# Depthwise kernels as band matrices over image rows, with the 1x1 fusion behind them

## The edit

The kernels are no longer folded into dense matrices. For a channel, each column kx of a depthwise kernel becomes a 64 x 64 band matrix over image rows. The bands are written to DRAM during the first phase (two rows of copies in each step), and read back as stationary operands, two channels at a time on the diagonal of a 128 x 128 tile. Their moving operand is the two channels' images, rows on the partitions, with the 64 columns of all four batches side by side. A pair of channels takes 15 fp32 matmuls (3 + 5 + 7 taps), 48 pairs in all, and the three sums go to DRAM. All batches are normalised first, in the same block. The later blocks load the sums with channels on the partitions and apply the 1x1 fusion as 24 fp32 matmuls of 512 columns to an image. The row of blocks is then: image 0's fusion alone, three blocks with token layers and the next image's fusion, and one with token layers alone.

```diff
+    tap_dram = nc.dram_tensor("tap_bands", (C, 2 * SIDE, TAPS_ALL), FP32, kind="Internal").ap()
+    dram["band_rows"] = nc.dram_tensor("band_rows", (C, SIDE, SIDE, TAPS_ALL), FP32, kind="Internal").ap()
...
+                @block.gpsimd
+                def _(pool):
+                    pool.memset(bands, 0.0).then_inc(bands_clear, 1)
+                    pool.wait_ge(bands_clear, 1)
+                    first = 0
+                    for k, side in enumerate(SIDES):
+                        for ky in range(side):
+                            pool.tensor_copy(bands[:, SIDE - 1 + side // 2 - ky, TAP_AT[k]:TAP_AT[k] + side],
+                                             dw_taps[:, first:first + side]).then_inc(bands_set, 1)
+                            first += side
...
+                def spread_bands(row):
+
+                    sp.dma_start(dram["band_rows"][:, row, :, :].rearrange("c m j -> c (m j)"),
+                                 tap_dram[:, SIDE - 1 - row:2 * SIDE - 1 - row, :].rearrange("c m j -> c (m j)")).then_inc(bands_spread, 16)
+
+                sp.wait_ge(bands_set, sum(SIDES))
+                sp.dma_start(tap_dram.rearrange("c q j -> c (q j)"), bands.rearrange("c q j -> c (q j)")).then_inc(bands_stored, 16)
...
+                        for i in due(SPREAD_AT, at):
+                            sp.wait_ge(bands_stored, 16)
+                            spread_bands(2 * w + i)
...
+                    if n == 0:
+                        pool.wait_ge(bands_stored, 16)
...
+PAIRS = C // 2
+W_RING, I_RING, O_RING = 3, 4, 3
...
+    img_dram = nc.dram_tensor("normed_map", (C, SIDE, BATCH, SIDE), FP32, kind="Internal").ap()
+    dw_dram = nc.dram_tensor("depthwise_map", (C, SIDE, BATCH, 3, SIDE), FP32, kind="Internal").ap()
...
-        w_hi = sb("w_hi", [128, KS * KS, C], FP16)
-        w_lo = sb("w_lo", [128, KS * KS, C], FP16)
-        w_mid = sb("w_mid", [128, CARRIED, KS, C], FP16)
...
+            bands = tmp("band_w", [128, W_RING, 128, TAPS_ALL])
+            image = tmp("image", [128, I_RING, BATCH, SIDE])
+            sums = tmp("dw_sums", [128, O_RING, BATCH, 3, SIDE])
...
+                    def load_bands(p):
+                        if p >= W_RING:
+                            sp.wait_ge(conv_done, p - W_RING + 1)
+                        for a in range(2):
+                            half = slice(SIDE * a, SIDE * a + SIDE)
+                            sp.dma_start(bands[half, p % W_RING, half, :].rearrange("h m j -> h (m j)"),
+                                         dram["band_rows"][2 * p + a, :, :, :].rearrange("h m j -> h (m j)")).then_inc(bands_loaded[p % W_RING], 16)
+
+                    def load_image(p):
+                        if p >= I_RING:
+                            sp.wait_ge(conv_done, p - I_RING + 1)
+                        sp.dma_start(image[:, p % I_RING, :, :].rearrange("p b w -> p (b w)"),
+                                     img_dram[2 * p:2 * p + 2, :, :, :].rearrange("c h b w -> (c h) (b w)")).then_inc(image_loaded[p % I_RING], 16)
+
+                    for p in range(W_RING):
+                        load_bands(p)
+                    for b in range(BATCH):
+                        sp.wait_ge(x0_added, b + 1)
+                        sp.dma_start(x0_dram[:, b, :], x0[:, b % 2, :]).then_inc(x0_stored, 16)
+                        sp.wait_ge(norm_ready, b + 1)
+                        sp.dma_start(img_dram[:, :, b, :], work[:, b % 2, :].rearrange("c (h w) -> c h w", w=SIDE)).then_inc(img_stored, 16)
+                        if b + 2 < BATCH:
+                            sp.wait_ge(x0_stored, 16 * (b + 1))
+                            sp.wait_ge(img_stored, 16 * (b + 1))
+                            for tile, src, landed in fx_of(b + 2):
+                                sp.dma_start(tile, src).then_inc(landed, 16)
+                    sp.wait_ge(img_stored, 16 * BATCH)
+                    for p in range(I_RING):
+                        load_image(p)
+                    for p in range(PAIRS):
+                        if p + W_RING < PAIRS:
+                            load_bands(p + W_RING)
+                        if p + I_RING < PAIRS:
+                            load_image(p + I_RING)
+                    sp.wait_ge(x0_stored, 16 * BATCH)
...
+                    pe.wait_ge(zeroed, 1)
+                    for p in range(PAIRS):
+                        pe.wait_ge(bands_loaded[p % W_RING], 32 * (p // W_RING + 1))
+                        pe.wait_ge(image_loaded[p % I_RING], 16 * (p // I_RING + 1))
+                        if p >= 2:
+                            pe.wait_ge(evicted, p - 1)
+                        flat = convp[:, p % 2, :, :].rearrange("p e n -> p (e n)")
+                        for k, side in enumerate(SIDES):
+                            pad = side // 2
+                            into = flat[:, k * BATCH * SIDE:(k + 1) * BATCH * SIDE].rearrange("p (b w) -> p b w", b=BATCH)
+                            for i, kx in enumerate([pad] + [kx for kx in range(side) if kx != pad]):
+                                left, right = max(0, pad - kx), min(SIDE, SIDE + pad - kx)
+                                last = pe.matmul(into[:, :, left:right], bands[:, p % W_RING, :, TAP_AT[k] + kx],
+                                                 image[:, p % I_RING, :, left + kx - pad:right + kx - pad],
+                                                 start=i == 0, stop=i == side - 1)
+                        last.then_inc(conv_done, 1)
...
+                    def scale_fused(b):
+                        act.wait_ge(fx_loaded[b % 2], 32 * (b // 2 + 1))
+                        act.activation(work[:, b % 2, :], work[:, b % 2, :], ACT.Identity, scale=scale0[:, :],
+                                       bias=shift0[:, b:b + 1]).then_inc(f_scaled, 1)
+
+                    def normalise(b):
+                        act.wait_ge(gn_var, b + 1)
+                        act.activation(small[:, b, 5:6], small[:, b, 4:5], ACT.Sqrt).then_inc(gn_root, 1)
+                        act.wait_ge(gn_ready, b + 1)
+                        act.activation(work[:, b % 2, :], x0[:, b % 2, :], ACT.Identity, scale=small[:, b, 6:7],
+                                       bias=small[:, b, 7:8]).then_inc(norm_ready, 1)
...
+                    scale_fused(0)
+                    scale_fused(1)
+                    for b in range(BATCH):
+                        normalise(b)
+                        if b + 2 < BATCH:
...
+                    for p in range(PAIRS):
+                        act.wait_ge(conv_done, p + 1)
+                        if p >= O_RING:
+                            act.wait_ge(sums_stored[p % O_RING], 16 * (p // O_RING))
+                        flat = convp[:, p % 2, :, :].rearrange("p e n -> p (e n)")
+                        act.activation(sums[:, p % O_RING, :, :, :],
+                                       flat[:, 0:3 * BATCH * SIDE].rearrange("p (k b w) -> p b k w", k=3, b=BATCH),
+                                       ACT.Copy).then_inc(evicted, 1)
+                        act.wait_ge(evicted, p + 1)
+                        act.dma_start(dw_dram[2 * p:2 * p + 2, :, :, :, :].rearrange("c h b k w -> (c h) (b k w)"),
+                                      sums[:, p % O_RING, :, :, :].rearrange("p b k w -> p (b k w)")).then_inc(sums_stored[p % O_RING], 16)
...
+                    def add_residual(b):
+
+                        dve.wait_ge(f_scaled, b + 1)
+                        dve.tensor_tensor(x0[:, b % 2, :], x0[:, b % 2, :], work[:, b % 2, :], ALU.add).then_inc(x0_added, 1)
+                        dve.wait_ge(x0_added, b + 1)
+                        for c in range(CHUNKS):
+                            last = dve.bn_stats(xb_stats[:, b, c, :], x0[:, b % 2, c * CHUNK:(c + 1) * CHUNK])
+                        chain(last)
+                        dve.bn_aggr(small[:, b, 0:2], xb_stats[:, b, :, :].rearrange("p c k -> p (c k)")).then_inc(mean_ready, 1)
...
+                    for b in range(BATCH):
+                        if b == 0:
+                            add_residual(1)
+                        group_norm(b)
+                        if 2 <= b + 1 < BATCH:
+                            add_residual(b + 1)
...
-        def by_taps(dve, out, k, first, rows, cols):
-
-            v = dw[:, first:first + rows * cols].rearrange("p (y x) -> p y x", y=rows)
-            return dve.tensor_tensor(out, wf[:, k, :].unsqueeze(1).unsqueeze(1).to_broadcast([C, rows, cols, C]),
-                                     v.unsqueeze(3).to_broadcast([C, rows, cols, C]), ALU.mult)
...
+        x0_group = sb("x0_group", [C, CONV_GROUPS, GROUP_TOKENS])
+        parts = sb("dw_parts", [C, CONV_GROUPS, GROUP_ROWS, 3, SIDE])
...
                     if conv:
                         for g in range(CONV_GROUPS):
-                            if g >= 2:
-                                sp.wait_ge(x1_ready, g - 1)
```

(224 more changed lines are left out.)

325 lines of the change are left out of this document (159 added, 166 removed).

## The computation

```python
x = mamba_layer(x)         # two state-space blocks over 4096 tokens, 1x1 fusion, batch norm, + x
# layer 1: group norm, three depthwise convolutions, 1x1 fusion
v = _gn(x)                 # 32 groups of 3 channels, eps 1e-5
x3 = dwconv(v, w3) + b3    # 3x3, 'SAME', one kernel per channel
x5 = dwconv(v, w5) + b5    # 5x5
x7 = dwconv(v, w7) + b7    # 7x7
x = x + einsum("bihw,oi->bohw", concat([x3, x5, x7], 1), wf) + bf   # wf: 96 x 288
# layers 2 and 3, on tokens t of 96 channels
for layer in (2, 3):
    t = t + linear_attention(layer_norm(t))     # no softmax: q (k^T v), six heads
    t = t + quantised_mlp(layer_norm(t))        # 96 -> 384 -> 96, products in fp8, sums in fp16
```

## Where the time went without the edit

| | |
|---|---|
| median of 3 runs | 4644.95 us (4638.95 to 4647.81) |
| profiled execution, its time | 4646.58 us |
| its span | 4644.8 us |
| TensorE matmul busy | 4056.8 us (87%) |
| VectorE busy | 3446.0 us (74%) |
| ScalarE busy | 2384.2 us (51%) |
| GpSimd busy | 2699.6 us (58%), none after the first phase but clearing |
| mean granted TensorE clock | 0.947 |
| mean DMA rate | 111 GB/s |

### Profiler output for the unedited kernel

The page is one execution under the profiler, slowest core; times in us unless marked ns, Lnnn a source line. Parts: engine busy times, 40 slices in busy tenths (PEclk is TensorE's granted clock), DMA queues, the critical chain, the costliest instruction groups (busy, mean ns, idle before and its releaser), DMA issues. The chain is left out here.

```text
span 4644.8 us, 44609 instructions
## 1 busy us (share of the span) xinstructions
PE 4056.8 (87%) x13538; PEld 1774.0 (38%) x13538; DVE 3446.0 (74%) x4139; ACT 2384.2 (51%) x3937; POOL 2699.6 (58%) x2183
## 2 busy tenths in 40 slices
PE   7989999899999999999989999853989888988964
PEld 2333333333333333333333333222555655655543
DVE  4999999999999999999999999966015415324345
ACT  5666667666666667666766666622012312312223
POOL 4888988989888988898888988860000000000000
PEclk8999999999999999999999999986999999999976
DMA  3555555545555455555554554543010010000000
GB/s 93 157 152 158 152 164 154 158 150 162 158 151 157 150 166 153 159 150 163 160 151 153 160 156 152 151 137 83 7 42 18 18 43 18 18 15 4 18 0 14
DMA packets 169772, 514.01 MB, mean 111 GB/s; under 512 B 28079, under 2 KB 31858, under 8 KB 167998
## 3 DMA queue, kind: packets, MB, share of 16 engines
q1 hardware_dynamic: 140862, 460.82, 33.2%
q10 hardware_dynamic: 28672, 50.35, 4.2%
HBM read 481.42 MB, written 23.07 MB: 109 GB/s over the span
## 5 line engine op out<-in xcount | busy, mean ns | idle before, releaser
L751 POOL TENSOR_TENSOR prod<-states,c_rows 128x512 f32<-128x512 f32 x1536 | 1926.1, 1271 | 252.6 <-DVE states L683 230.0
L683 DVE TENSOR_TENSOR_SCAN states<-decay,carry,bpsum 128x512 f32<-128x512 f32 x1344 | 1682.7, 1263 | 0.0
L412 PE MATMUL ypsum<-prod,identity 128*128 128x512 f32 x3072 | 1611.9, 608 | 1.2 <-POOL prod L751 1.0
L518 ACT ACTIVATE decay<-delta,decay_rate 128x512 f32<-128x512 f32 x1344 | 934.4, 711 | 315.0 <-DVE states L683 309.5
L663 DVE TENSOR_TENSOR bpsum<-bpsum,dx 128x512 f32<-128x512 f32 x1344 | 909.4, 677 | 102.6 <-PE bpsum L405 90.5
L412 PEld LDWEIGHTS ypsum<-prod,identity 128*128 128x128 f32 x3072 | 588.2, 195 | 445.9 <-issue 288.0
L405 PE MATMUL bpsum<-b_rows,select 96*128 96x512 bf16 x1344 | 525.9, 392 | 237.2 <-DVE states L683 233.9
L1168 PE MATMUL convp<-img_hi,w_hi 96*96 96x512 f16 (+1 forms) x1568 | 484.4, 386 | 65.2 <-PEq L1571 49.0
L405 PEld LDWEIGHTS bpsum<-b_rows,select 96*128 96x128 bf16 x1344 | 130.3, 97 | 977.8 <-DVE states L683 677.7
L1529 DVE SCALAR_TENSOR_TENSOR x<-convp,unscale,x_group 96x1024 f32<-96x1024 f32 x16 | 20.5, 1278 | 407.9 <-PE convp L1168 407.9
L683 DVE TENSOR_TENSOR_SCAN states<-bpsum,carry,drive 128x512 f32<-128x512 f32 x192 | 245.0, 1276 | 85.3 <-issue 65.0
(11 more groups left out here) (218 smaller groups left out, 4726.5 us busy)
## 6 DMA issues: line engine op xcount, KB each, us to landing
c_rows<-bc_map SPq DMA_DIRECT2D x512, 512.0 KB, 3.8
c_rows<-bc_map SPq DMA_DIRECT2D x512, 256.0 KB, 4.0
b_wide<-bc_map ACTq DMA_DIRECT2D x128, 256.0 KB, 4.3
b_wide<-bc_map ACTq DMA_DIRECT2D x128, 128.0 KB, 4.5
x_in<-in_x SPq DMA_DIRECT2D x16, 384.0 KB, 6.7
fused_map<-fused SPq DMA_DIRECT2D x16, 384.0 KB, 5.5
work<-fused_map SPq DMA_DIRECT2D x4, 1536.0 KB, 10.1
x<-in_x SPq DMA_DIRECT2D x4, 1536.0 KB, 16.9
```

The costliest lines, as they stand in the source:

```text
L412: pe.matmul(ypsum[:, group % Y_BANKS, :], identity[:, :], prod[:, n % P_RING, :], start=s == 0, stop=s == STATES - 1).then_inc(summed, 1)
L518: act.activation(into, delta[k % 2][:, g, :], ACT.Exp, scale=decay_rate[:, ORDER[k][0], g, s:s + 1]).then_inc(done, 1)
L683: dve.tensor_tensor_scan(states[:, n % H_RING, :], by, add, carry[:, at, u:u + 1], ALU.mult, ALU.add).then_inc(scanned, 1)
L751: pool.tensor_tensor(prod[:, n % P_RING, :], states[:, n % H_RING, :], c_rows[:, n // C_STATES % C_RING, n % C_STATES, :], ALU.mult).then_ ...
```

## A guess before measuring

It took TensorE's dense convolution to set the pace after the first phase, on the path or beside token work: 4645 - 354 - 200 + 245 + 60 + 5 = 4401 us, predicted as 4400 us, range 4310 to 4500 us.

## Measured

Run time went down by 3.5%.

The kernel with the change takes 4482.95 us (median of 4 runs, 4480.8 to 4486.03), the kernel before in the same comparison 4643.92 us. The ratio is 0.9654, with a 95% interval of 0.9638 to 0.9671, so 161 us are gained. The profiled execution has a span of 4480.5 us.

A forecast was written before the change was run, and what follows sets the result against it.

The forecast's parts named there:

- the first phase: Opening stage, ending near 3105 us: forecast to gain copies worth 5 us.
- Image 0's block: Image 0 alone, 3200 to 3440 us: forecast to shrink from 240 to about 40 us, saving 200 us.
- the price of a band matmul: New band stage: 720 fp32 matmuls, 0.22 to about 0.4 us each, 160 to 300 us, taken as 245 us.
- the load as a question, hidden or not: Band matmul of 256 columns: 0.22 us if its weight load hides, about 0.4 us if it doesn't.
- This bound: Band stage's data movement: 1.0 MB per channel pair at 193 GB/s, 5.3 us a pair, 255 us in all.
- Preparation: Normalising four images through DRAM before the bands: 155 us against 95 us, 60 us more.
- the mixed blocks: Three blocks with token layers and convolution, 3440 to 4447 us: from 336 to 218 us each, saving 354 us.

## Looking back

### Why the prediction was right, and where it was 83 us off

**The main cause.** The kernel is faster because the dense convolution, 252 matmuls to a group of rows, leaves the three blocks that also run token layers. They fall from 338, 341 and 319 us to 209, 208 and 208 us, 373 us in all. Image 0's own dense convolution gives another 196 us. The band matmuls take back 333 us, their preparation 68 us and the first phase 4 us, so 164 us are left by the profiled spans, 161 us by the medians. That the matmuls are the cause is shown on the kernel before: with 10 of 252 matmuls of a group kept and the other work of the blocks left in, the same blocks took 238, 236 and 211 us and the kernel 4157.0 us. So 314 of the 373 us come with the dense matmuls. The forecast for these blocks was 354 us saved and 218 us each. It took the last block, which has token layers alone and lasts 198 us, as their floor and added 20 us for the fusion. They came out at 209 us, 9 us better each. From that, the blocks would give 27 us more than forecast, but the forecast had also read them 8 us too long before (1007 us for 999), so they gave 19 us more.

**Image 0's block.** The forecast let it shrink from 240 to 40 us. Its fusion took 44 us.

**The step that failed: the price of a band matmul.** The forecast priced the 720 fp32 matmuls at 245 us. They took 333 us, 0.46 us each, outside the 160 to 300 us that it gave. It took two rows of 512 columns, whose follower starts 0.86 us behind the first, for two fp32 matmuls of 0.43 us. They are one: the trace shows an fp32 matmul as two rows. In the kernel after, 720 matmuls in the program are 1440 rows in the profile. In the kernel before, 1536 products on GpSimd are summed by 3072 rows. At 0.43 us to a row of 512 columns, 251 columns need 0.21 us a row, 0.42 us a matmul and 303 us in all. So the columns alone cost as much as the forecast's upper bound, which it had meant for a weight load that doesn't hide. That this bound came near the truth was luck, and the total stayed inside the range of 4310 to 4500 us, by 17 us, because the range was wide and the other terms were close. The Trainium skill's page "FP8 and Floating Point Precision", in the section "TensorE Precision Notes", gives true FP32 four passes through the array. By that rule an estimate for 512 columns at 2.4 GHz is 2048 cycles, 0.853 us. The trace agrees, with 0.86 us for the two rows.

**What came on top.** The rest, from 0.42 to 0.46 us, is the weight load. The 128 weights of a row lie 60 bytes apart. TensorE's loading side is busy for 40.00 of 40 us with one load per row, at a pace of 0.230 us a row. With 128 weights taken side by side (other values, but the same loads, columns and counts), the load fell from 326 to 190 ns by the rows, the pace to 0.211 us and the kernel to 4454.1 us, 29 us less. With half of the columns in 12 of a pair's 15 matmuls, the pace stayed 0.230 us and the kernel took 4478.1 us. The forecast had the load as a question, hidden or not, and hadn't asked what its stride does to it. The Trainium skill's page "SBUF — State Buffer", in the section "Door 1: The DMA port swizzle", says that SBUF has 16-byte cachelines and that an access that crosses to a new line pays a penalty. Here every weight is on a line of its own, and the slower strided load agrees in direction. That this is the mechanism wasn't isolated, since only two spacings (4 and 60 bytes) were run.

**Data movement.** The forecast's 245 us leaned on 5.3 us for the 1.0 MB that a pair of channels moves. The pair took 6.90 us, with a DMA share of 0.49, and 6.34 us with weights side by side, with a share of 0.56. In the band stage TensorE waited for data only ahead of the first matmul (18.9 us). This bound didn't act.

**Preparation.** The forecast had 155 us before the bands instead of 95. It took 171 instead of 103, +68 for +60. With ScalarE's order changed so that image 1 doesn't wait for image 2's load, the first band matmul came 13 us earlier and the kernel took 4473.1 us.

**The sum with measured terms:** 4645 - 373 - 196 + 333 + 68 + 4 = 4481 us, against 4483 us measured. Against the forecast's terms the band matmuls missed by 88 us, preparation by 8 and image 0 by 4; the mixed blocks gave back 19 and the first phase 1.

**Where the rest of the gain went.** The dense convolution was 4032 matmuls of 0.212 us, about 854 us of TensorE. Taking 3872 of them away, 820 us, brought 490 us (4647.1 to 4157.0): 177 us in image 0's block, where 968 of them (205 us) had run almost alone, and 314 us in the mixed blocks, where 2904 of them had been 615 us of TensorE. The half that brought nothing had run in waits of the token layers or had kept the clock up for the work around it: the mean granted clock of these blocks fell from 0.95 to 0.62 with the matmuls gone. How much is due to either wasn't separated. The bands are only 333 us of TensorE, but they run alone, with VectorE and GpSimd idle, and every microsecond of them is on the path.

### What to carry to other kernels

Here work that ran beside another stage cost half of its busy time, and work moved to a stage of its own cost all of it: price both by the lengths of the blocks, not by engine time. Before the price of an instruction is read from a row, count the rows against the program's instructions. An operand laid out for the DMA may be read by TensorE at a stride: when a matmul has few columns, compare its weight load with its columns first.

### What the runs showed of the hardware that was not expected

- A weight load of 128 x 128 fp32 with its columns 60 bytes apart paces a row at 0.230 us, with half as many moving columns too. With contiguous weights the rows show 190 ns, and 251 columns pace the row at 0.211 us.
- TensorE's granted clock falls where the dense matmuls go. These are the three mixed blocks in one window each: the kernel before, with 98 and with 10 of 252 matmuls to a group, and the kernel after (start:end, length, busy per engine, clock, DMA):

```profile
3448.00:4446.50 998.50, 899.08 (x5144) 566.31 (x5144) 394.29 (x604) 249.57 (x366) 0.00 (x0) 0.95 0.08 22
...
3316.70:4121.00 804.30, 555.16 (x3296) 372.13 (x3296) 389.06 (x605) 250.14 (x366) 0.00 (x0) 0.78 0.10 26
...
3271.20:3956.30 685.10, 367.16 (x2240) 278.13 (x2240) 389.73 (x605) 250.49 (x366) 0.00 (x0) 0.62 0.12 31
...
3656.20:4282.10 625.90, 404.06 (x2256) 278.60 (x2256) 358.27 (x559) 213.37 (x348) 0.00 (x0) 0.69 0.16 38
```

  TensorE is busy for 90% of the first window and 65% of the last. So the gain was made with TensorE at the lower of its two clock levels for part of the time. What that costs wasn't tried.
- The block with token layers alone takes 198 us in both kernels.
